# A decoder layer on one core: one cast of the self-attention moved from VectorE to ScalarE, and three pieces of work put at other places in their engines' programs

**Profile.** How to read it: one execution, slowest core, us unless ns; L and a number is a source line. 1 busy time by engine, 2 the same in 40 slices (tenths; PEclk the granted TensorE clock), 3 DMA queues, 4 the chain that set the end, 5 groups by cost and what they waited for, 6 DMA issues and landing times. The chain is left out here.

```text
span 1236.1 us, 21867 instructions
## 1 busy us (share of the span) xinstructions
PE 1003.9 (81%) x8049; PEld 682.7 (55%) x8049; DVE 852.8 (69%) x1409; ACT 700.4 (57%) x1039; POOL 243.6 (20%) x216
## 2 busy tenths in 40 slices
PE   4888996999457777777777777777779989999998
PEld 3745744888345444444444444444557765556566
DVE  6857546999687899999999999999661521111126
ACT  3453362455426899999999999999223202212221
POOL 1134063556250200000000000000533610000014
PEclk9999998999678799999999999999779989999999
DMA  8200004110000000000000000000040395131215
GB/s 320 96 1 1 1 2 154 51 34 17 9 0 13 31 1 2 1 0 0 0 0 0 0 0 0 0 0 0 1 151 27 135 379 230 60 116 64 69 56 182
DMA packets 24854, 68.14 MB, mean 55 GB/s; under 512 B 2722, under 2 KB 6818, under 8 KB 23778
## 3 DMA queue, kind: packets, MB, share of 16 engines
q1 hardware_dynamic: 20114, 52.48, 11.3%
q0 software_dynamic: 4400, 14.42, 3.7%
q10 hardware_dynamic: 288, 0.52, 0.1%
HBM read 49.07 MB, written 18.35 MB: 55 GB/s over the span
## 5 line engine op out<-in xcount | busy, mean ns | idle before, releaser
L1313 DVE TENSOR_REDUCE cs_top<-cs_s_b 128x1 f32<-128x512 f32 x256 | 164.8, 685 | 16.7 <-PE cs_s_b L1342 7.6
L1350 PE MATMUL cs_tp<-ident,cs_p_int 128*128 128x128 f16 x2048 | 158.4, 221 | 7.5 <-ACT cs_pT L1293 2.8
L1287 ACT ACTIVATE cs_p_int<-cs_s_b,cs_bias,cs_step_now 128x1024 int16<-128x1024 f32 x128 | 154.1, 1204 | 11.6 <-DVE cs_bias L1320 5.3
L1301 DVE TENSOR_REDUCE cs_top<-cs_s_a 128x1 f32<-128x1024 f32 x128 | 155.5, 1215 | 7.2 <-PE cs_s_a L1342 7.2
L1350 PEld LDWEIGHTS cs_tp<-ident,cs_p_int 128*128 128x128 f16 x2048 | 122.1, 98 | 60.3 <-issue 45.6
L1342 PE MATMUL cs_s_b<-k_parts,q_int 96*128 96x512 bf16 x256 | 79.0, 391 | 93.4 <-ACT cs_p_int L1287 93.1
L1287 ACT ACTIVATE cs_p_int<-cs_s_a,cs_bias,cs_step_now 128x1024 int16<-128x1024 f32 x128 | 152.8, 1194 | 0.0
L1293 ACT CAST cs_pT<-cs_tp 128x1024 bf16<-128x1024 int16 x128 | 129.5, 1012 | 3.3 <-PE cs_tp L1350 2.7
L2159 PE MATMUL ff_h<-ff_experts,ff_zgT 128*128 x368 | 115.1, 467 | 1.0 <-ACT ff_zgT L1798 0.9
L1446 POOL TENSOR_TENSOR co_o<-co_o,v_step 128x512 f32<-128x512 f32 x8 | 10.7, 1331 | 467.6 <-DVE co_o L1468 467.6
L1342 PE MATMUL cs_s_a<-k_parts,q_int 96*128 96x512 bf16 x256 | 79.4, 393 | 22.9 <-ACT cs_p_int L1287 18.7
(11 more groups left out here) (278 smaller groups left out, 2099.0 us busy)
## 6 DMA issues: line engine op xcount, KB each, us to landing
ff_experts<-in_experts_dram SPq DMA_DIRECT2D x8, 2176.0 KB, 14.6
slots<-sa_zero SPq DMA_DIRECT2D x1, 5888.0 KB, 25.8
ff_zg<-slots POOLq DMA_DIRECT2D x23, 256.0 KB, 2.9
run_y<-ff_yv SPq DMA_DIRECT2D x23, 256.0 KB, 2.0
ff_raw<-in_weights_dram SPq DMA_DIRECT2D x6, 768.0 KB, 5.8
ck_raw<-in_ctxT_dram SPq DMA_DIRECT2D x8, 512.0 KB, 3.3
stage<-in_cwkv_dram SPq DMA_DIRECT2D x2, 1024.0 KB, 6.8
out_dram<-x_res SPq DMA_DIRECT2D x8, 256.0 KB, 2.0
```

The lines of the kernel that those rows point to most:

```text
L1287: nc.scalar.activation(p_int[:, u, half * HALF:(half + 1) * HALF], s[:, :], ACT.Exp, bias=bias[:, u:u + 1], scale=step_now[:, h:h + 1], ac ...
L1301: nc.vector.tensor_reduce(top[:, u, 0:1], s_a[u][:, :], AX_X, ALU.max).then_inc(max_ok, 1)
L1313: nc.vector.tensor_reduce(top[:, u, 1 + c:2 + c], s_b[:, c * 512:(c + 1) * 512], AX_X, ALU.max).then_inc(max_ok, 1)
L1350: ins = nc.tensor.transpose(tp[:, k, :], p_int[:, u, key:key + P].bitcast(F16), ident16[:, :])
```

**Timings so far.**

| | before |
|---|---|
| median of 3 runs | 1237.45 us (1233.51 to 1237.78) |
| profiled execution | 1237.78 us, span 1236.1 us, granted clock 0.95 |
| TensorE (PE) busy | 1003.9 us, 81% |
| VectorE (DVE) busy | 852.8 us, 69% |
| ScalarE (ACT) busy | 700.4 us, 57% |
| GpSimd (POOL) busy | 243.6 us, 20% |
| TensorE busy from 80 to 120 us and from 160 to 200 us | 35.04 and 35.83 of 40 us |
| ScalarE busy in the same stretches | 19.03 and 17.66 of 40 us |

**Reference program.**

```python
def feature_map(t, gamma, beta):
    return layer_norm(t * gamma + beta)          # over the 32 values of a head

h = layernorm(x)
q = feature_map(h @ Wq.T, gamma, beta) * 32 ** (-0.5)
k = feature_map(h @ Wk.T, gamma, beta)
v = h @ Wv.T
attn = jnp.einsum('bqhd,bkhd->bhqk', q, k) ** 2
attn = jnp.where(tril, attn, 0.0)
o = jnp.einsum('bhqk,bkhd->bqhd', attn, v)
z = jnp.sum(attn, axis=-1)
x = x + (o / (z + 1e-05)) @ Wo.T
x = x + cross_attention(layernorm(x), ctx)
x = x + feed_forward(layernorm(x))
```

**Modification.**

- `high_out(n)`, a copy of the quotient of group n to its high part, is done by ScalarE; until now VectorE did it at the end of `divide(n)`. In the first loop it stands behind `squares(n + 1)`; `high_out(2)` stands ahead of `read_qkT(4)` and `high_out(3)` ahead of `read_v(5)`. In the second loop `high_out(n - 1)` stands behind `squares(n)`.
- On ScalarE `roots(4)` moves from behind `squares(2)` to ahead of it, behind `high_out(0)`.
- On VectorE `finish_features(4)` moves from behind `divide(2)` to ahead of `take_sums(2)`, and `take_sums(n)` waits for the quotient of group n - 1.
- For tile 1, VectorE does `low_z(2)` and `norm(3)` ahead of `add_beta(1)`, no longer behind it, and TensorE does `transpose_z(2)` ahead of all of `project_qkv(1)`, no longer between its second and third product.
- ScalarE's copy of two columns at the start of its program goes.

```diff
--- before.py
+++ after.py
@@ -315,8 +315,11 @@
                         act.wait_ge(s_ok, use + 1)
                         nc.scalar.activation(att[:, part, j, cols], ring[use % RING][:, cols], ACT.Square).then_inc(att_ok, 1)
 
+            def high_out(n):
+                act.wait_ge(o32_ok, n + 1)
+                nc.scalar.copy(oT_hi[:, n % HG, :], o32[:, :]).then_inc(ohi_ok, 1)
+
             act.wait_ge(made_ok, 3)
-            nc.scalar.copy(root[:, 0, 0:2], eps[:, :])
             read_z(0)
             high_weights(0, 0)
             high_weights(0, 1)
@@ -341,11 +344,15 @@
             squares(0)
             square_features(4)
             squares(1)
+            high_out(0)
+            roots(4)
             squares(2)
-            roots(4)
+            high_out(1)
             squares(3)
+            high_out(2)
             read_qkT(4)
             read_z(6)
+            high_out(3)
             read_v(5)
             square_features(5)
             roots(5)
@@ -361,6 +368,9 @@
             read_qkT(7)
             for n in range(HG, 2 * HG):
                 squares(n)
+                if n > HG:
+                    high_out(n - 1)
+            high_out(2 * HG - 1)
 
         @block.vector
         def _(v_):
@@ -430,6 +440,8 @@
 
             def take_sums(n):
                 v_.wait_ge(av_ok, BT * (n + 1))
+                if n:
+                    v_.wait_ge(o32_ok, n)
                 nc.vector.tensor_scalar(rec[:, :], den[:, :], ATT_EPS, None, ALU.add).then_inc(nd_read, 1)
                 nc.vector.tensor_copy(num_sb[:, :], num[:, :]).then_inc(nd_read, 1)
 
@@ -439,8 +451,6 @@
                 if n:
                     v_.wait_ge(olo_ok, n)
                 nc.vector.tensor_tensor(o32[:, :], num_sb[:, :], rec[:, :], ALU.mult).then_inc(o32_ok, 1)
-                v_.wait_ge(o32_ok, n + 1)
-                nc.vector.tensor_copy(oT_hi[:, n % HG, :], o32[:, :]).then_inc(ohi_ok, 1)
 
             def add_out(n):
                 v_.wait_ge(out_ok, n + 1)
@@ -469,14 +479,10 @@
             norm(2)
             variances(0)
             for n in range(1, 5):
-                if n > 1:
-                    low_z(n + 1)
-                if 1 < n < 5:
+                low_z(n + 1)
+                if n + 2 < 7:
                     norm(n + 2)
                 add_beta(n)
-                if n == 1:
-                    low_z(2)
-                    norm(3)
                 finish_features(n - 1)
                 centre(n)
                 if n == 1:
@@ -490,9 +496,9 @@
             divide(0)
             take_sums(1)
             divide(1)
+            finish_features(4)
             take_sums(2)
             divide(2)
-            finish_features(4)
             take_sums(3)
             low_z(6)
             norm(7)
@@ -630,11 +636,7 @@
             project_qkv(0, [0])
             transpose_z(1)
             project_qkv(0, [1, 2])
-            project_qkv(1, [0, 1])
-            transpose_z(2)
-            project_qkv(1, [2])
-            transpose_qk(0)
-            for n in range(2, 5):
+            for n in range(1, 5):
                 transpose_z(n + 1)
                 project_qkv(n)
                 transpose_qk(n - 1)
```

**Effect.** New time over old: 1.0061, so slower.

| | before | after |
|---|---|---|
| median of 7 runs each | 1237.78 us (1233.51 to 1239.16) | 1244.13 us (1242.32 to 1248.27) |
| profiled execution | 1237.78 us, span 1236.1 us | 1247.11 us, span 1245.4 us |
| mean granted clock in it | 0.95 | 0.948 |

The changed kernel is slower: the ratio of after to before is 1.0061, with a 95% interval of 1.0042 to 1.0081. The medians lie 6.35 us apart. A ratio is not the quotient of the two medians (1.0051 here). Ratios and intervals in this document leave out one disturbed execution of the kernel before, of 5194 us.

The account below looks back on a forecast made before the run. TensorE, busy about 35 of every 40 us and tied to ScalarE's squares in the attention loops, bounds the block. 3.8 + 3.2 + 1.8 + 1.4 + 0.2 - 2.7 = +7.7 us gives about 1245 us, range 1238 to 1251.

Parts of the forecast that it names:

- The waits in the loops: Attention loops: ScalarE stands for the quotient before late squares; +3.8 us in the second, +3.2 and +1.8 in the first.
- the casts VectorE loses: Attention loops: the casts taken from VectorE, 0.43 us each, were said to be off the path.
- The order at tile 1: Projections: VectorE adds beta to tile 1 after low_z(2), not in idle time; two adds of 0.68 us, +1.4 us.
- the early transposes: Projections at tile 1: transposes issued earlier win nothing, since the same wait sets the pace.
- The warming copy: Block start: removing ScalarE's copy is free, as the activation table still loads at the block's start.
- Finishing tile 4's features earlier: Behind the first loop: removes TensorE's 2.73 us wait before its transposes at 110.84 us; -2.7 us.
- The tail: Tail of the block: it gets the slower copy, +0.2 us.
- The other side: Both loops: scores issued ahead cover late squares, leaving +1.4 and -2.7, 1236 us; chances: within 0.5% 0.28, faster 0.05.

**Why the prediction was right, and where a step of it was not.**

**The main cause.** The kernel is slower because ScalarE, which runs its program in order, now stands in front of the squares of the third and fourth group of each attention loop until VectorE has made the quotient of the group before the last. With only this cast moved, the kernel took 1242.93 us against 1235.85 us; with the cast given back to VectorE in the changed kernel, 1237.25 us against 1236.08 us; and with the cast kept on ScalarE but, in front of these four groups, issued behind the first part of the squares, 1236.3 us, also against 1236.08 us. So it is neither the cast's 0.62 us nor the handoff to another engine, but the place. In the kernel before the quotient was done at 174.35 us in the second loop (173.42 us and 0.93 us), 1.2 us after the squares had begun (173.12 us); now these wait for it and for the cast, and the wait goes on to TensorE, which has only two steps of scores ahead: in the second loop the groups came 1.79 and 1.64 us further apart.

**The waits in the loops, forecast at 3.8 us in the second and 5.0 us in the first.** Right in mechanism and, for the waits themselves, near in size. The table gives the distance in us from one group's squares to the next, by the start of their first parts in the traces; groups 0 to 3 are the first loop and 4 to 7 the second, and in the last column the cast is on ScalarE but behind the first part of the squares:

| group | before | after | cast moved alone | cast later |
|---|---|---|---|---|
| 1 to 2 | 8.12 | 11.08 | 10.66 | 8.13 |
| 2 to 3 | 8.25 | 12.49 | 11.40 | 8.44 |
| 5 to 6 | 8.13 | 9.92 | 9.91 | 8.12 |
| 6 to 7 | 8.13 | 9.77 | 9.77 | 8.37 |

The second loop lost 1.79 + 1.64 = 3.4 us. In the first loop the wait ahead of group 2 was 2.96 us (3.2 forecast; the two roots of tile 4 behind the cast are 0.4 us of it, as 10.66 us without them shows). Group 3 came 4.24 us later behind group 2 than before. This is its first part in the kernel before:

```profile
98.53 2.06 ACT L316 ACTIVATE stage<-sa_sc 128x512 f32<-128x512 f32 x4 [1.65 <-PE sa_sc L582]
```

And this in the changed kernel, behind the cast:

```profile
107.47 0.62 ACT L320 CAST sa_oT_hi<-sa_o 128x512 fp32r<-128x512 f32 x1 [3.16 <-DVE sa_o L453]
107.99 2.05 ACT L316 ACTIVATE stage<-sa_sc 128x512 f32<-128x512 f32 x4
```

Of the 4.24 us, 1.85 us came in from TensorE itself: the sums of group 1 were ready to be taken 5.56 us after group 2's squares began, and 3.71 us before the change. The rest, 2.39 us, is the wait (1.8 forecast). That the casts VectorE loses are off the path fits too: without them on VectorE, and with the cast issued later on ScalarE, the kernel was not shown to be faster than the kernel before (ratio 0.9988, 0.9974 to 1.0002).

**What the sum had no term for: TensorE's clock.** In the changed kernel's first loop TensorE idled 2.71 us for late squares and resumed at 96.61 us, and then ran at half clock (a granted clock of 0.50 is 1.2 of 2.4 GHz). A table of that loop by stretch (us; busy us of PE, PEld, DVE, ACT, POOL; granted clock; DMA share; GB/s):

```profile
92.00:96.00 4.00, 1.91 (x24) 0.42 (x16) 2.50 (x2) 1.43 (x5) 1.96 (x2) 1.00 0.00 0
96.00:100.00 4.00, 3.39 (x28) 1.39 (x32) 0.00 (x0) 3.17 (x8) 1.79 (x2) 0.51 0.00 0
100.00:104.00 4.00, 4.00 (x50) 2.17 (x44) 2.90 (x3) 1.33 (x4) 1.27 (x1) 0.64 0.02 4
```

The granted clock was 0.51 and 0.64, where the kernel before had 1.00, and those are the 1.85 us. The same happened at 108 to 112 us (0.71, another 1.3 us up to the taking of group 2's sums) and at the end of the block, where the clock was 0.69 from 200 to 205 us and the output products took 1.5 us longer (201.18 to 212.13 us up to the last add, against 192.57 to 201.98). In two profiles without the cast's waits (the cast back on VectorE, the cast later) the clock was 1.00 from 88 to 120 us. But half clock also came behind shorter pauses. In the kernel before, TensorE paused 0.78, 1.16 and 1.03 us at the start of the first loop, and its clock fell to 0.57:

```profile
76.00:80.00 4.00, 3.36 (x28) 1.76 (x32) 0.00 (x0) 2.97 (x9) 2.21 (x2) 0.57 0.00 0
```

With the cast issued later the same kind of pauses (0.78, 1.16 and 1.03 us) left it at 1.00 from 76 to 84 us. So a single profile's losses at half clock are in part chance. The half clock also fits the profiled executions' distance of 9.3 us, where the medians lie 6.35 us apart: of 24 executions of the changed kernel, the eight with a mean clock of 0.947 to 0.949 took 1244.2 to 1251.2 us and the sixteen with 0.950 to 0.953 took 1241.8 to 1245.7 us. Whether the slower ones lost their time at these very places is not shown.

**The order at tile 1, forecast at +1.4 us.** Right in mechanism, as the adds of beta went from 32.49 us, in idle time, to 37.54 us, behind the wait for z. In the changed kernel's profile it cost 1.2 us (the read of v of tile 4 was 2.2 us late, and 1.04 of that came from the start). The forecast also said that the early transposes win nothing. What was missed is that they stop TensorE: it idled 2.36 us for them, and in the profiles of three other kernels with this order the clock then fell to 0.50 and the delay was 1.5 to 1.7 us larger.

**The warming copy, said to be free, since the table would still load at the block's start.** This step was wrong. Without the copy the load of 1.28 us stands at 11.68 us, behind the wait for the first transposes, and everything behind it starts later, the first squares by 1.09 us. Its size is in the trace of that change alone; its time (ratio 1.0012, 0.9995 to 1.0030) does not show it by itself. The Trainium skill, ScalarE: Activation LUTs, section "What ACT_TABLE_LOAD costs", gives about 1283 ns for a load, and the trace agrees with 1.28 us. Its section "Step-by-step: what each stage is for" says that the compiler places the load right before the ACTIVATE that needs it; that too is what the row shows, and read against the program, where a wait stands ahead of that instruction, it would have corrected the step.

**Finishing tile 4's features earlier, forecast at -2.7 us.** Right in mechanism and too small. Done alone it made the kernel faster by a ratio of 0.9970 (0.9956 to 0.9984), 3.6 us. The wait of 2.73 us went, and with it the half-clock stretch that had followed it (0.73 from 112 to 116 us).

**The tail, forecast at +0.2 us.** Right: from the taking of the sums of group 6 to the first output product it is 7.79 us after (193.39 to 201.18) and 7.61 us before (184.96 to 192.57).

**The sum.** Forecast were 7.7 us and 1245 us; measured were 6.35 us and 1244.13 us. That agreement is partly luck. Left out were 1.1 us for the table load and, in the profile, 4.7 us at half clock in the loop and at the block's end; the gain of 3.6 us was put at 2.7 us; and against these losses stands a stretch at half clock that the kernel before had in its profile (0.66 from 155 to 160 us) and the changed one did not. The sum also took TensorE to be busy for 35 of every 40 us of the whole block, which is so behind the first 40 us (22.7 there); no term hangs on that.

**The other side, that scores issued ahead cover the late squares.** It fell. TensorE's waits ahead of scores grew from 2.4 to 10.2 us. The two parts at the start (ratio 1.0017) and the earlier features (0.9970) nearly cancel, and what is left is the cast: 1.0055 alone. By the medians the three parts are +2.7, -3.6 and +7.1 us, +6.1 together, against 6.35 measured.

**What to carry to other kernels.**

Before work moves to an engine that is less busy, look up when its input is made and what stands behind it in that engine's program: ScalarE was busy less than half of the loop, but a 0.62 us cast cost 1.6 us and more each time, because its input was made after the squares behind it were due; issued one part of the squares later it cost 0.24 us. With the cast issued later the four casts that have no squares of their loop behind them still waited 16.9 us, and that kernel took 1236.3 us, against 1236.08 us for the kernel before; so the total of an engine's waits doesn't price a move. Take a one-off load or warming instruction out only after looking at which wait its successor stands behind. And price a pause of TensorE like the ones here (1.9 to 2.7 us) as the pause and, in some executions, a stretch at half clock behind it, which took 1.3 to 1.9 us in the changed kernel; the same holds for the gain when such a pause is taken away.

**What the runs showed of the hardware that was not expected.**

The same pause of TensorE had different sequels. With the new order at tile 1 it idled 2.36 us in the changed kernel's profile, and the clock stayed at 1.00; it idled 2.37 us in the kernel that had only the start changed, and the clock was 0.50 from 34 to 36 us, so products of 512 columns started 0.43 us apart and not 0.23. The Trainium skill, TensorE: Matmul & The Clock Gate, section "Wait — 56ns, not 53.3ns?", gives 426.7 and 215.7 ns for these distances at 1.2 and 2.4 GHz; the traces agree with the first, and show 0.23 us at the second, where weight loads stand between the products. In the loops pauses of 2.71 and 2.03 us were followed by half clock (0.51 and 0.71 in the stretches that hold it), and a pause of 1.57 us in the second loop of the kernel with the cast moved alone was not (1.00 from 185 to 190 us). Ahead of the output products a pause of 1.93 us had both: the clock was 0.69 from 200 to 205 us in the changed kernel, and 1.00 from 195 to 210 us in the kernel with the cast moved alone.
